# Turning the gates one expert earlier, and a new order of the small steps in the last layer

## The chip, the cores and the metric

The kernel runs on all 8 cores of one Trainium2 chip. The metric is device time in microseconds of the slowest core. Each core takes one batch element (of 2) and every fourth position of its 1024, so 256 tokens in two tiles of 128; the first, recurrent stage is computed by all four cores of a batch element alike.

## The reference

```python
def reference(x, cond, ...):
    x = x + L0_ffn(L0_cond(cond, x, W_z, U_z, C_z, ...), gate_w, w1, b1, w2, b2)
    x = x + L1_ffn(L1_cond(x, cond, weight), w_gate, w_up, w_down)
    return x

# L0_cond: a gated recurrence over 1024 steps; its states h go on
# L0_ffn, a mixture of 14 experts:
probs = softmax(h @ gate_w.T)
top2_p, top2_i = top_k(probs, 2)
w = top2_p / max(top2_p.sum(-1), 1e-10)
hh = gelu(h @ w1[e] + b1[e])                 # for every expert e
moe = sum over the two chosen e of w_e * (hh @ w2[e] + b2[e])
out = clip(h + moe, -100, 100)
# L1_ffn, with ternary weights and activations rounded to integers per token:
gate = silu(bitlinear(x, w_gate)); up = bitlinear(x, w_up)
out = bitlinear(gate * up, w_down)           # scale from max |gate * up| of the token
```

## The kernel before

Every engine has its own program, written out by hand, and runs it in its order; semaphores tie the engines together. There is no planner: the order of the lines in an engine's block is the order of its work.

**Stages.** Up to about 119 us the recurrence is solved by sweeps. From there the logits, the softmax and the choice of the two experts run on VectorE (`chained` lines up to L1253, which writes `gate` and gives `gate_made`), while TensorE computes the first experts. The experts' stage goes to about 204 us, the last layer to the end.

**An expert on TensorE.** All 14 experts are computed for all 256 tokens. The products are made of float16 high and low parts. `up(e, half)` (L515) is half of the product with the first matrix, 12 matmuls; `down(e)` (L527) is the product with the second, 16 matmuls on the high part of the hidden values and 8 on the low part. The loop at L587 runs `down(e)`, then `up(e + 2, 0)` and `up(e + 2, 1)`; the up products of experts 0 and 1 and `turn_states` (L565), which puts the states into the bank `p_base`, stand in front of it. `down(e)` waits for the low half of its matrix (`lo_made`), for the hidden values (`hid32_made`), and for `acc_made` at 2(e - 1): both accumulations of expert e - 2 must have read the bank that it overwrites. `turn_gates` (L559) transposes the gates, `base` (L571) adds gates times `b2` to `p_base`. `weight_sums` (L508) follows `down(8)` and waits for six `magnitudes`.

**ScalarE.** `hidden(e)` (L810) is the gelu (L818) and the float16 high part (L823), in two halves, and waits for VectorE's low part of expert e - 1. `high(e, which)` (L802, L808) splits weights. Between `high(3, 0)` and `hidden(2)` it squares the rows for the last layer's norm (L837). The copy `gateT` (L848) stands behind `hidden(2)`.

**VectorE.** `hidden_low(e)` (L1216, L1220) and `low(e, which)` (L1222, L1224) make low parts; `accumulate(e)` (L1281, L1286) adds gate times the down product, once for each tile. The loop at L1294 runs `hidden_low(e + 1)`, `low(e + 1, 1)`, `low(e + 3, 0)`, then `accumulate(e)`; for e = 1 the copy of the base out of PSUM (L1302) and `accumulate(0)` stand in front of `accumulate(1)`. For e from 2 to 7 a `magnitudes` (L1259, L1261) follows.

**DMA.** SyncE's queue loads experts 10 to 13 (L275), each after the low half that sets its buffer free.

**The last layer's tail.** VectorE: `product(t, half)` (L1337, L1341) is gate times up, `steps(t)` (L1344) the maximum of the token (L1347), the step (L1349) and its reciprocal (L1351), `integers(t, half)` (L1353, L1355) takes the rounding constant off. ScalarE rounds tile 0 and the second half of tile 1 (L881); between them stand its copies `turned(0)` and `turned(1)` (L875) of the transposed integers. VectorE rounds the first half of tile 1 (L1369) and makes the last copy (L1376). TensorE, for each tile: two `keep_busy` matmuls before tile 1 (L327), four transposes for each half (L641) when `hq_made` allows, eight matmuls (L650) that wait for the copies. In front of tile 0 stand five and six further `keep_busy` matmuls, the six released by tile 0's reciprocal. L1380 scales and adds the result for each tile.

Of the kernel before, what the change touches and what calls it, by code (L numbers as in the profile page):

```python
# [5 lines left out]
P = 128  # L6
NB, T, D = 2, 1024, 256
KD = D // P
NE, FF = 14, 512
# [5 lines left out]
TOK = T // RES  # L15
NT = TOK // P
# [33 lines left out]
ALU, ACT = mybir.AluOpType, mybir.ActivationFunctionType  # L50
# [7 lines left out]
def build(nc, a):  # L58
    ctx = ExitStack()
    with ctx:  # L60
# [95 lines left out]
        acc, x1 = (cut(room, 5648 + i * 512, NT * D).rearrange("p (n d) -> p n d", n=NT) for i in range(2))  # L156
        mix_pair = cut(room, 6672, 1024).rearrange("p (i c) -> p i c", i=2)
        mix_y, mix_sq = (mix_pair[:, i].rearrange("p (k c) -> p k c", k=KD) for i in range(2))
        gateT = cut(room, 7696, TOK)[0:NE]
# [29 lines left out]
        p_small, p_base = banks[6], banks[7]  # L189
# [131 lines left out]
        def _(pe):  # L321
# [193 lines left out]
            def up(e, half):  # L515
                if half == 0 and e > 1:
                    pe.wait_ge(s["lo_made"], done_at[e, 0])
                if e > 1:
                    pe.wait_ge(s["hid32_made"], 2 * (e - 2) + half + 1)
                for f in (2 * half, 2 * half + 1):  # L520
                    for i, (part, states) in enumerate(((0, hT_hi), (1, hT_hi), (0, hT_lo))):
                        for k in range(KD):
                            last = mm(p_up[e % 2][half][:, f % 2 * TOK:(f % 2 + 1) * TOK], w1_part(e, part)[:, k, f * P:(f + 1) * P],  # L523
                                      states[:, k], start=(i + k == 0), stop=(i == 2 and k == KD - 1), skip_group_check=True)
                last.then_inc(s["up_made"], 1)
# [20 lines left out]
            def last_down():  # L546

                e = NE - 1
                w2 = w_raw(e, 1).rearrange("p (k c) -> p k c", k=KF)
                pe.wait_ge(ld_e[e], 16)  # L550
                pe.wait_ge(s["acc_made"], NT * (e - 1))
                pe.wait_ge(s["gelu_made"], KF * NE)
                for t in range(NT):
                    for f in range(KF):
                        last = mm(p_dn(e, t), hid[:, f, t * P:(t + 1) * P], w2[:, f], start=(f == 0), stop=(f == KF - 1),
                                  skip_group_check=True)
                    last.then_inc(s["dn_made"], 1)
# [29 lines left out]
            for e in range(NE):  # L587
                if e == NE - 1:
                    last_down()
                    break  # L590
                down(e)
                if e == 8:
                    weight_sums()
                if e == 1:
                    turn_gates()
                if e + 2 < NE:
                    up(e + 2, 0)
                if e == 1:
                    base()
                if e + 2 < NE:  # L600
                    up(e + 2, 1)

            pe.wait_ge(s["mix_chain"], KD)
            for k in range(KD):
# [29 lines left out]
            for t in range(NT):  # L634
# [8 lines left out]
                for k in range(KI):  # L643
                    if k % (KI // 2) == 0:
                        half = k // (KI // 2)
# [8 lines left out]
        def _(act):  # L654
            A = nc.scalar.activation
# [182 lines left out]
            def sign(i):  # L838
# [2 lines left out]
                act.wait_ge(s["pool_chain"], 6)  # L841
                A(l1_q[:, i], l1_raw[:, i], ACT.Sign, bias=round_down[:]).then_inc(s["wq_made"], 1)

            for e in range(2, NE):
                hidden(e)
                if e == 2:
                    act.wait_ge(s["gateT_made"], 1)
                    A(gateT, p_small[0:NE, P:P + TOK], ACT.Copy).then_inc(s["gateT_copied"], 1)  # L848
                if e < NE - 1:
                    high(e, 1)  # L850
                if e + 2 < NE:
                    high(e + 2, 0)
                if e == NE - 2:
                    sign(0)
# [33 lines left out]
        def _(dve):  # L888
            V = nc.vector
# [391 lines left out]
            def accumulate(e):  # L1281
                for t in range(NT):
                    dve.wait_ge(s["dn_made"], NT * e + (t + 1 if e == NE - 1 else NT))
                    if e:
                        dve.wait_ge(s["acc_made"], NT * (e - 1) + t + 1)
                    V.scalar_tensor_tensor(out=acc[:, t], in0=p_dn(e, t), scalar=(gate_dn if e < NE - 1 else gate)[:, t, e:e + 1], in1=acc[:, t],  # L1286
                                           op0=ALU.mult, op1=ALU.add).then_inc(s["acc_made"], 1)
                    if e == NE - 1:
                        dve.wait_ge(s["acc_made"], NT * e + t + 1)
                        V.tensor_scalar(acc[:, t], acc[:, t], -100.0, 100.0, ALU.max, ALU.min).then_inc(s["clip_made"], 1)  # L1290
                        dve.wait_ge(s["clip_made"], t + 1)
                        V.tensor_tensor(x1[:, t], x_res[:, t], acc[:, t], ALU.add).then_inc(s["x1_made"], 1)

            for e in range(1, NE):  # L1294
                if e + 1 < NE - 1:
                    hidden_low(e + 1)
                    low(e + 1, 1)
                if e + 3 < NE:
                    low(e + 3, 0)
                if e == 1:  # L1300
                    dve.wait_ge(s["base_made"], 1)
                    V.tensor_copy(acc.rearrange("p n d -> p (n d)"), p_base[:, 0:NT * D]).then_inc(s["base_taken"], 1)  # L1302
                    dve.wait_ge(s["base_taken"], 1)
                    accumulate(0)
                accumulate(e)

                if 2 <= e <= 7:
                    magnitudes((e - 2) // 2, e % 2)
                if e == 8:
                    weight_scales()  # L1310
                if 8 <= e <= 11:
                    rounded((e - 8) // 2, e % 2)
                if e == 12:
                    rounded(2, 0)
                    rounded(2, 1)
# [25 lines left out]
                V.scalar_tensor_tensor(out=sg[:, t, c], in0=p_ffn_up[t][half][:], scalar=u_step[:, t:t + 1], in1=sg[:, t, c],  # L1341
                                       op0=ALU.mult, op1=ALU.mult).then_inc(s["hh_made"], 1)

            def steps(t):  # L1344
                one = slice(t, t + 1)
                dve.wait_ge(s["hh_made"], 2 * t + 2)
                V.tensor_reduce(h_max[:, one], sg[:, t], X, ALU.max, apply_absolute_value=True).then_inc(s["h_chain"], 1)  # L1347
                dve.wait_ge(s["h_chain"], 3 * t + 1)
                V.tensor_scalar(h_step[:, one], h_max[:, one], 1e-5, 1.0 / 127.0, ALU.max, ALU.mult).then_inc(s["h_chain"], 1)  # L1349
                dve.wait_ge(s["h_chain"], 3 * t + 2)  # L1350
                V.reciprocal(h_inv[:, one], h_step[:, one]).then_inc(s["h_chain"], 1)  # L1351

            def integers(t, half):  # L1353
                c = slice(half * 512, (half + 1) * 512)
                V.tensor_scalar(hq[:, t, c], hr[:, t, c], ROUND, 127.0, ALU.subtract, ALU.min).then_inc(s["hq_made"], 1)  # L1355

            dve.wait_ge(s["steps_made"], 2)
            product(0, 0)
            product(0, 1)
            steps(0)  # L1360
            product(1, 0)
            product(1, 1)
            for half in range(2):
                dve.wait_ge(s["hr_made"], half + 1)
                integers(0, half)
            steps(1)

            dve.wait_ge(s["h_chain"], 3 * NT)
            V.tensor_scalar(hr[:, 1, 0:512], sg[:, 1, 0:512], h_inv[:, 1:2], ROUND, ALU.mult, ALU.add).then_inc(s["hr_own"], 1)  # L1369
# [72 lines left out]
```

## Time and profile before

| | us |
|---|---|
| median of 3 runs | 226.69 (226.49 to 226.74) |
| profiled execution | 226.72 |
| its span, core 1 (the slowest) | 225.2 |
| spans of the other cores | 222.1 to 224.3 |
| busy in the span: TensorE, VectorE, ScalarE | 187.3, 186.1, 168.6 |
| granted TensorE clock, mean | 0.977 |

All views are of core 1, in us from the start of its span; spans are some 1.5 us shorter than the device time. Records of TensorE overlap each other, since a matmul starts before the modelled end of the one in front of it. Idle time in square brackets is that in front of an instruction, with what released it.

### The profile page before, as it was taken

What the parts mean: (1) busy time and instruction counts of PE and PEld (TensorE: products, weight loads), DVE (VectorE), ACT (ScalarE), POOL (GpSimd) and SP (SyncE); (2) the same over time, 40 slices, a digit from 0 to 9 for tenths busy, and PEclk for the clock granted to TensorE, in tenths of its full rate; (3) what the DMA queues carried; (4) which work ended last, traced back from release to release, by engine and by line L of the source; (5) the groups of instructions that cost most, each with busy time, mean ns of one, the idle gap of its engine ahead of it and who ended that gap; (6) DMA issues with size and microseconds to landing.
All of it is one profiled execution on the core that took longest, in us unless ns stands there. A gap on an engine that the chain in (4) does not pass through costs nothing.

```text
span 225.2 us, 4594 instructions; the slowest of 8 cores (222.1 to 225.2 us)
## 1 busy us (share of the span) xinstructions
PE 187.3 (83%) x1409; PEld 141.8 (63%) x1409; DVE 186.1 (83%) x357; ACT 168.6 (75%) x312; POOL 9.0 (4%) x26
## 2 busy tenths in 40 slices
PE   0186789997899996777846999699999999998873
PEld 0064466665788873434425788588888888885332
DVE  0369979999968899999995575979999999867593
ACT  2348878887889888777673987959999979876651
POOL 7000000000000000000001204000000000000000
PEclk9999999999999999999985699999999999999999
DMA  4999980000088000000000799653510000000001
GB/s 117 283 304 351 342 298 22 0 4 0 3 234 325 4 1 0 0 3 0 0 0 0 236 284 370 237 186 109 210 63 0 0 3 0 4 0 1 0 3 47
DMA packets 4515, 22.77 MB, mean 101 GB/s; under 512 B 894, under 2 KB 1292, under 8 KB 2316
## 3 DMA queue, kind: packets, MB, share of 16 engines
q1 hardware_dynamic: 4348, 22.47, 30.2%
q8 instruction: 12, 0.20, 0.3%
q14 instruction: 11, 0.09, 0.1%
q10 hardware_dynamic: 144, 0.01, 0.0%
HBM read 22.21 MB, written 0.26 MB: 100 GB/s over the span
## 4 chain that ended last, share of the span: by engine, by line
PE 55%; DVE 18%; issue 13%; ACT 8%; DMA 3%; DVEq 1%; ACTq 0%
PE bank L336 17%; PE bank L523 16%; PE bank L537 10%; PE bank L542 5%; PE bank L331 3%; DVE room L1080 3%; DMA head<-in_first 3%; DVE room L1159 2%; DVE room L1092 2%; DVE room L1347 1%; DVE w_split_sb L1224 1%; DVE room L1286 1%; DVE main L1341 1%; ACT keep L673 1%; ACT room L679 1%
## 5 line engine op out<-in xcount | busy, mean ns | idle before, releaser
L336 PE MATMUL bank<-parts 128*128 128x256 f16 x192 | 28.9, 308 | 13.8 <-ACT parts L667 9.9
L717 ACT ACTIVATE room<-bank,vb_act 128x256 f32<-128x256 f32 x72 | 30.2, 477 | 10.9 <-PE bank L336 10.4
L523 PE MATMUL bank<-hT_hi,w_split_sb 128*128 128x256 f16 x224 | 35.6, 284 | 0.0
L336 PEld LDWEIGHTS bank<-parts 128*128 128x128 f16 x192 | 20.7, 111 | 18.8 <-issue 14.9
L818 ACT ACTIVATE room<-bank,b_sb 128x256 f32<-128x256 f32 x56 | 23.1, 466 | 7.6 <-PE bank L523 6.2
L537 PE MATMUL bank<-w_split_sb,room 128*128 128x256 f16 x208 | 24.8, 272 | 1.9 <-DVE room L1286 1.9
L331 PE MATMUL bank<-pre,ident_in 128*128 128x512 f16 x72 | 23.6, 382 | 2.2 <-DVE room L1092 2.2
L523 PEld LDWEIGHTS bank<-hT_hi,w_split_sb 128*128 128x128 f16 x224 | 22.8, 103 | 3.8 <-issue 0.5
L336 PE MATMUL bank<-room,parts 128*128 128x256 f16 x144 | 21.5, 272 | 3.3 <-DVE room L1165 3.3
L336 PE MATMUL bank<-state,parts 128*128 128x256 f16 x160 | 22.8, 273 | 0.8 <-ACT state L764 0.8
L537 PEld LDWEIGHTS bank<-w_split_sb,room 128*128 128x128 f16 x208 | 20.1, 98 | 4.7 <-issue 2.2
L523 PE MATMUL bank<-hT_lo,w_split_sb 128*128 128x256 f16 x112 | 22.4, 283 | 0.0
L336 PEld LDWEIGHTS bank<-room,parts 128*128 128x128 f16 x144 | 13.4, 97 | 13.0 <-issue 6.9
L1220 DVE TENSOR_TENSOR room<-room 128x1024 f16<-128x1024 f32 x13 | 15.8, 1219 | 6.3 <-ACT room L823 6.1
L1224 DVE SCALAR_TENSOR_TENSOR w_split_sb<-main,w_split_sb 128x1024 f16<-128x1024 f32 x16 | 19.1, 1216 | 0.4 <-ACT w_split_sb L808 0.2
L336 PEld LDWEIGHTS bank<-state,parts 128*128 128x128 f16 x160 | 15.6, 98 | 5.7 <-issue 1.3
L823 ACT ACTIVATE room<-room 128x512 f16<-128x512 f32 x26 | 16.4, 631 | 2.7 <-ACT room L818 0.4
L808 ACT ACTIVATE w_split_sb<-main 128x1024 f16<-128x1024 f32 x16 | 16.3, 1041 | 0.0
L975 DVE TENSOR_TENSOR_SCAN state<-keep,taken 128x515 f16<-128x515 f16 x12 | 14.7, 1226 | 0.0
L1080 DVE TENSOR_TENSOR_SCAN room<-room 128x515 f32<-128x515 f32 x12 | 14.7, 1222 | 0.0
L1286 DVE SCALAR_TENSOR_TENSOR room<-bank,room 128x256 f32<-128x256 f32 x28 | 12.2, 474 | 2.1 <-PE bank L542 1.9
L542 PE MATMUL bank<-w_split_sb,room 128*128 128x256 f16 x104 | 13.5, 273 | 0.0
(200 smaller groups left out, 320.6 us busy)
## 6 DMA issues: line engine op xcount, KB each, us to landing
main<-in_w SPq DMA_DIRECT2D x10, 1024.0 KB, 12.3
head<-in_w SPq DMA_DIRECT2D x4, 1024.0 KB, 8.2
head<-in_first SPq DMA_DIRECT2D x2, 768.0 KB, 9.8
head<-in_first SPq DMA_DIRECT2D x2, 512.0 KB, 9.6
pre<-in_wgT SPq DMA_DIRECT2D x1, 1024.0 KB, 13.4
pre<-in_wuT SPq DMA_DIRECT2D x1, 1024.0 KB, 14.0
pre<-in_wdT SPq DMA_DIRECT2D x1, 1024.0 KB, 17.2
head<-in_uw SPq DMA_DIRECT2D x1, 768.0 KB, 13.0
```

The source lines that it names most:

```text
L331: mm(sums(gt, n)[:], weights[:], pre[:, part, gt, n % NBL], start=(part == pieces[0]), stop=True, skip_group_check=True)
L336: last = mm(sum_m(gt, n, m), weights[:, gt, k, m * P:(m + 1) * P], values[:, k], start=(first and k + m == 0), stop=True, skip_group_check ...
L523: last = mm(p_up[e % 2][half][:, f % 2 * TOK:(f % 2 + 1) * TOK], w1_part(e, part)[:, k, f * P:(f + 1) * P], states[:, k], start=(i + k == ...
L537: mm(p_dn(e, t), hid_hi[:, e % 2, f, t * P:(t + 1) * P], w2_part(e, part)[:, f], start=(t + part + f == 0), stop=True, skip_group_check=True)
L542: last = mm(p_dn(e, t), hid_lo[:, e % 2, f, t * P:(t + 1) * P], w2_part(e, 0)[:, f], start=False, stop=True, skip_group_check=True)
L717: last = A(values[:, n % of, m], sum_m(gt, n, m), ACT.Tanh, bias=vb_act[:, gt * KD + m:gt * KD + m + 1], scale=0.5 / SUM_SCALE)
L808: A(w_part(e, which, 0), w_raw(e, which), ACT.Copy, scale=W_SCALE).then_inc(s["hi_made"], 1)
L818: A(hid[:, f], p_up[e % 2][half][:, f % 2 * TOK:(f % 2 + 1) * TOK], ACT.Gelu, bias=b1_sb[:, e, f:f + 1], scale=1.0 / PRE_SCALE).then_inc(s ...
L823: A(hid_hi[:, e % 2, 2 * half:2 * half + 2], hid[:, 2 * half:2 * half + 2], ACT.Copy).then_inc(s["hid32_made"], 1)
L1080: scan_ = V.tensor_tensor_scan(flat(state32[:, n % NBL])[:, 0:SPAN], flat(keep[:, n % 3])[:, 0:SPAN], flat(taken[:, n % 2])[:, 0:SPAN], 0. ...
L1220: V.tensor_tensor(hid_lo[:, e % 2], hid, hid_hi[:, e % 2], ALU.subtract).then_inc(s["hid_made"], 1)
L1224: V.scalar_tensor_tensor(out=w_part(e, which, 1), in0=w_raw(e, which), scalar=W_SCALE, in1=w_part(e, which, 0), op0=ALU.mult, op1=ALU.subt ...
```

## The change

Two things. On TensorE `turn_gates` and `base` move from the pass of the loop for expert 1 to that for expert 0: the gates are turned between `up(2, 0)` and `up(2, 1)`, and `base` follows `up(2, 1)`, ahead of `down(1)`. ScalarE's copy of the turned gates moves ahead of `hidden(2)`. VectorE's copy of the base and `accumulate(0)` move ahead of the loop, so ahead of `hidden_low(2)`, `low(2, 1)` and `low(4, 0)`; `accumulate(1)` keeps its place.

In the last layer's tail the maximum of tile 1 comes directly after its products, `integers(0, 0)` stands between the maximum and the step, `integers(0, 1)` between the step and the reciprocal. The arithmetic is the same, and so are the numbers of instructions.

```diff
--- before.py
+++ after.py
@@ -591,14 +591,14 @@
                 down(e)
                 if e == 8:
                     weight_sums()
-                if e == 1:
+                if e + 2 < NE:
+                    up(e + 2, 0)
+                if e == 0:
                     turn_gates()
                 if e + 2 < NE:
-                    up(e + 2, 0)
-                if e == 1:
+                    up(e + 2, 1)
+                if e == 0:
                     base()
-                if e + 2 < NE:
-                    up(e + 2, 1)
 
             pe.wait_ge(s["mix_chain"], KD)
             for k in range(KD):
@@ -841,11 +841,10 @@
                 act.wait_ge(s["pool_chain"], 6)
                 A(l1_q[:, i], l1_raw[:, i], ACT.Sign, bias=round_down[:]).then_inc(s["wq_made"], 1)
 
+            act.wait_ge(s["gateT_made"], 1)
+            A(gateT, p_small[0:NE, P:P + TOK], ACT.Copy).then_inc(s["gateT_copied"], 1)
             for e in range(2, NE):
                 hidden(e)
-                if e == 2:
-                    act.wait_ge(s["gateT_made"], 1)
-                    A(gateT, p_small[0:NE, P:P + TOK], ACT.Copy).then_inc(s["gateT_copied"], 1)
                 if e < NE - 1:
                     high(e, 1)
                 if e + 2 < NE:
@@ -1291,17 +1290,16 @@
                         dve.wait_ge(s["clip_made"], t + 1)
                         V.tensor_tensor(x1[:, t], x_res[:, t], acc[:, t], ALU.add).then_inc(s["x1_made"], 1)
 
+            dve.wait_ge(s["base_made"], 1)
+            V.tensor_copy(acc.rearrange("p n d -> p (n d)"), p_base[:, 0:NT * D]).then_inc(s["base_taken"], 1)
+            dve.wait_ge(s["base_taken"], 1)
+            accumulate(0)
             for e in range(1, NE):
                 if e + 1 < NE - 1:
                     hidden_low(e + 1)
                     low(e + 1, 1)
                 if e + 3 < NE:
                     low(e + 3, 0)
-                if e == 1:
-                    dve.wait_ge(s["base_made"], 1)
-                    V.tensor_copy(acc.rearrange("p n d -> p (n d)"), p_base[:, 0:NT * D]).then_inc(s["base_taken"], 1)
-                    dve.wait_ge(s["base_taken"], 1)
-                    accumulate(0)
                 accumulate(e)
 
                 if 2 <= e <= 7:
@@ -1341,12 +1339,16 @@
                 V.scalar_tensor_tensor(out=sg[:, t, c], in0=p_ffn_up[t][half][:], scalar=u_step[:, t:t + 1], in1=sg[:, t, c],
                                        op0=ALU.mult, op1=ALU.mult).then_inc(s["hh_made"], 1)
 
-            def steps(t):
+            def steps(t, between=None):
                 one = slice(t, t + 1)
                 dve.wait_ge(s["hh_made"], 2 * t + 2)
                 V.tensor_reduce(h_max[:, one], sg[:, t], X, ALU.max, apply_absolute_value=True).then_inc(s["h_chain"], 1)
+                if between:
+                    between(0)
                 dve.wait_ge(s["h_chain"], 3 * t + 1)
                 V.tensor_scalar(h_step[:, one], h_max[:, one], 1e-5, 1.0 / 127.0, ALU.max, ALU.mult).then_inc(s["h_chain"], 1)
+                if between:
+                    between(1)
                 dve.wait_ge(s["h_chain"], 3 * t + 2)
                 V.reciprocal(h_inv[:, one], h_step[:, one]).then_inc(s["h_chain"], 1)
 
@@ -1360,10 +1362,8 @@
             steps(0)
             product(1, 0)
             product(1, 1)
-            for half in range(2):
-                dve.wait_ge(s["hr_made"], half + 1)
-                integers(0, half)
-            steps(1)
+
+            steps(1, between=lambda half: (dve.wait_ge(s["hr_made"], half + 1), integers(0, half)))
 
             dve.wait_ge(s["h_chain"], 3 * NT)
             V.tensor_scalar(hr[:, 1, 0:512], sg[:, 1, 0:512], h_inv[:, 1:2], ROUND, ALU.mult, ALU.add).then_inc(s["hr_own"], 1)
```

## Rows read from the trace of the kernel before

**Rows 1.** Chain that ended last, 126 to 150 us: start, duration, what.
```profile
141.68 1.22 DVE w_split_sb L1224
142.89 0.61 DVE room L1302
...
144.08 0.48 DVE room L1286
```

**Rows 2.** Timeline, 125 to 155 us: start, duration, engine, line, operation, shapes, count, idle before.
```profile
133.88 0.19 DVE L1253 TENSOR_TENSOR room<-room 128x28 f32<-128x28 f32 x1
...
135.91 0.84 ACT L818 ACTIVATE room<-bank,b_sb 128x256 f32<-128x256 f32 x2 [0.84 <-DVE room L1220]
136.01 1.91 PE L537 MATMUL bank<-w_split_sb,room 128*128 128x256 f16 x16
...
138.63 0.38 PE L562 MATMUL bank<-ident,room 128*14 128x128 f32 x2
...
139.10 1.23 DVE L1220 TENSOR_TENSOR room<-room 128x1024 f16<-128x1024 f32 x1 [2.20 <-ACT room L823]
139.11 0.38 ACT L848 ACTIVATE room<-bank 14x256 f32<-14x256 f32 x1 [0.19 <-PE bank L562]
...
140.25 1.13 PE L575 MATMUL bank<-b_sb,room 14*128 14x256 f32 x4
...
143.68 1.66 DVE L1286 SCALAR_TENSOR_TENSOR room<-bank,room 128x256 f32<-128x256 f32 x4 [0.18 <-DVE room L1302]
143.94 0.63 ACT L823 ACTIVATE room<-room 128x512 f16<-128x512 f32 x1
...
144.70 1.91 PE L537 MATMUL bank<-w_split_sb,room 128*128 128x256 f16 x16 [1.91 <-DVE room L1286]
145.26 1.22 DVE L1220 TENSOR_TENSOR room<-room 128x1024 f16<-128x1024 f32 x1
...
152.18 1.23 DVE L1220 TENSOR_TENSOR room<-room 128x1024 f16<-128x1024 f32 x1 [1.53 <-ACT room L823]
```

**Rows 3.** Windows: length, busy time (instructions) of each engine, granted clock, DMA share, GB/s.
```profile
117.00:118.00 1.00, 0.00 (x0) 0.03 (x1) 0.84 (x7) 0.62 (x2) 0.00 (x0) 0.54 0.00 0
126.00:127.00 1.00, 1.00 (x6) 0.71 (x5) 0.68 (x4) 0.91 (x3) 0.00 (x0) 0.50 1.05 393
128.00:129.00 1.00, 1.00 (x11) 0.90 (x10) 0.01 (x1) 0.91 (x3) 0.00 (x0) 1.00 1.05 246
```

**Rows 4.** Timeline of the last layer's tail, 199 to 226 us.
```profile
215.16 1.41 DVE L1341 SCALAR_TENSOR_TENSOR main<-bank,room,main 128x512 f32<-128x512 f32 x2
...
216.49 0.82 DVE L1355 TENSOR_SCALAR main<-main 128x512 bf16<-128x512 f32 x2
...
217.22 1.21 DVE L1347 TENSOR_REDUCE room<-main 128x1 f32<-128x1024 f32 x1
...
217.53 1.09 ACT L875 ACTIVATE main<-bank 128x512 bf16<-128x512 bf16 x2 [0.76 <-PE bank L641]
...
218.27 1.08 PE L650 MATMUL bank<-parts,main 128*128 128x256 bf16 x8 [0.44 <-ACT main L875]
...
218.79 0.16 DVE L1351 RECIPROCAL room<-room 128x1 f32<-128x1 f32 x1
219.05 0.81 ACT L881 ACTIVATE main<-main,round_up,room 128x512 f32<-128x512 f32 x1 [0.44 <-DVE room L1351]
...
219.19 0.59 PE L327 MATMUL bank<-parts,ident_bf 128*128 128x512 bf16 x2
...
220.23 0.72 PE L641 MATMUL bank<-ident_bf,main 128*128 128x128 bf16 x8 [0.44 <-DVE main L1355]
220.71 0.60 ACT L875 ACTIVATE main<-bank 128x512 bf16<-128x512 bf16 x1 [0.84 <-PE bank L641]
...
221.45 1.03 PE L650 MATMUL bank<-parts,main 128*128 128x256 bf16 x8 [0.51 <-ACT main L875]
...
222.59 0.48 DVE L1380 SCALAR_TENSOR_TENSOR main<-bank,room 128x256 f32<-128x256 f32 x1 [0.72 <-PE bank L650]
```

## The prediction

> **What bounds the kernel now.** All times are of core 1, the slowest, in us from its span's start. I read the chain of waits first, then the timeline of the two stretches that the diff touches, then the clock by windows. From 129 to 201 us the chain is almost nothing but TensorE matmuls of the experts, so this stage is TensorE-bound, with one break: TensorE has finished expert 3's up product and expert 2's down product may not start. The chain goes through VectorE there: the copy of the base (L1302), then accumulate(0) (L1286), then the down product at 144.70 [rows 1]. TensorE's records show 1.91 us of idle time in front of it [rows 2]. A matmul's record overlaps the next: 24 matmuls take 2.62 us (136.01 to 138.63), 0.109 each, while one record is about 0.27 long (1.91 for 16, less 15 steps) [rows 2]. So TensorE could have gone on 0.16 before the last record's end of 142.79, at 142.63, and the hole is worth 2.07 us.
>
> The last layer, from 210 us, is not TensorE-bound. It is a chain over VectorE, TensorE and ScalarE, and each hand-over counts [rows 4].
>
> **The expert part: what is late now.** Nothing in the base is late by itself. The gates exist at 134.07, they are turned only at 138.63 and copied at 139.11, and base() ends at 141.38 (140.25 + 1.13). VectorE then still has the low halves of expert 2's second and expert 4's first matrix in front of the copy, since the copy stands behind them in its program; it starts at 142.89 in the chain [rows 1, 2].
>
> **What moves.** (a) turn_gates goes behind up(2, 0), at 134.70 (136.01 less the 12 matmuls of up(2, 1)). The gates' last operation ends at 134.07 (133.88 + 0.19), so TensorE waits for nothing, with 0.6 to spare. It takes 0.22, two matmuls of 0.109. up(2, 1) comes that much later, to 136.23, and ScalarE needs it only after the first half of expert 2's activations, at 137.4 (135.91 + 0.84 + 0.63, the two kinds of records there); no cost.
> (b) ScalarE's gateT copy goes ahead of hidden(2). It started 0.48 after the first turn matmul (138.63 to 139.11) and lasts 0.38: now 135.18 to 135.56. ScalarE idles there for 0.84, until 135.91, waiting for VectorE's L1220; the copy is hidden by that wait, with 0.35 to spare [rows 2]. If that cover were gone, it would cost at most 0.38 of ScalarE, and that is behind nobody's last wait.
> (c) base() goes behind up(2, 1): TensorE reaches it at 136.01 + 0.22 = 136.23, when the gates are already copied. It ends at 137.36. It moves the same 1.1 us of TensorE work in front of down(1) that was behind it, so down(1) comes 1.3 later and up(3, 1) ends when it did.
> (d) VectorE's copy and accumulate(0). VectorE waits for base_made with hidden_low(2) queued behind. It is idle anyway: 2.20 us in front of L1220 at 139.10 [rows 2]. New: copy from about 137.5 (0.68), 0.2 for its semaphore, and two accumulations at a spacing of 0.40 (1.66 for four of 0.47): VectorE is free for hidden_low(2) at about 139.2, against 139.10 before, so 0.1 late. low(2, 1) then ends near 141.5, and TensorE asks for it at 142.63: 1.1 to spare. ScalarE's split for it no longer has the gateT copy in front and is 0.4 earlier.
>
> **The sum of this part.** At 142.63 TensorE finds acc_made, lo_made and hid32_made all there; the down product starts there. Gain 2.07 at most. What is late next? TensorE stays in front only if VectorE follows. Later on VectorE runs back to back. Its slack is the 1.53 us in front of L1220 at 152.18. It needs 2.07 now. It gets 1.53 plus what it gains before: expert 3's hidden_low waits for ScalarE's record that ends at 144.57 (143.94 + 0.63), plus 0.17, so 144.75 against 145.26, 0.51 earlier [rows 2]. That is 2.04 of 2.07: VectorE is within 0.03 of being the bound. I take **2.04**, bounds 1.8 and 2.07: the low end if each of the moved VectorE operations slips by 0.1. SP's loads of experts 10 to 13 are released by the low halves; low(2, 1) keeps its time and the later ones are earlier by what TensorE gains, so no transfer is newly late.
>
> **The last layer.** Before, VectorE ran products(1, ·) to 216.57, both integer steps of tile 0 from 216.49, the maximum of tile 1 from 217.22 (1.21), the two small steps, and tile 1's reciprocal ended at 218.95; ScalarE's rounding of the last quarter followed at 219.05 [rows 4]. After, the maximum comes first: it must wait for the product just made, 0.1 (as between 218.95 and 219.05), so 216.67 to 217.88. Integers (0, 0) overlap its end by 0.09 (as 217.31 to 217.22): 217.80 to 218.22. The small step, then integers (0, 1), 218.25 to 218.67, then the reciprocal, to 218.75. What is removed: two semaphore gaps of 0.1 and the work's place, 0.2 of VectorE in all. What is added: tile 0's integers are late, the first by 1.31 (216.91 to 218.22), the second by 1.36 (217.31 to 218.67), because the 1.21 us maximum is now in front of both.
>
> Who waits for them? TensorE turns them, ScalarE copies, TensorE multiplies tile 0, runs two keep_busy matmuls, and only then turns tile 1: all in program order. ScalarE's first copy came 0.62 after the first integers (216.91 to 217.53), so 218.84; the second by its spacing of 0.49 at 219.33, ended 219.93 (0.60 each) [rows 4]. keep_busy came 0.57 after that end (218.62 to 219.19), now 220.50; two matmuls of 512 columns take 0.43 (four steps of 0.109): tile 1's turn starts at 220.93, against 220.23. It had waited for its integers; now these are there at 219.9, and it waits for TensorE's queue instead. **+0.70.** The rest follows unchanged: ScalarE's copy 220.71 to 221.41, the down product 221.45 to 222.15, the last operation 222.59 to 223.29 [rows 4]. A second branch: ScalarE's rounding stands behind its two copies, so it starts at 219.84 (0.1 before the second copy's end) instead of 219.05 and lasts 0.81; integers (1, 1) end at 221.2 (0.14 for the hand-over, 0.42), turned and copied by VectorE at 222.3; the down product wants that half at 222.6, four matmuls behind 222.15, so this branch has 0.2 to spare. Bounds: +0.5 (both integer steps closer to the maximum's end than I count), +0.9 (no overlap between VectorE operations). The Trainium skill, "VectorE: DVE Perf Modes", section "The DRAIN you can't avoid", says that leaving out the semaphores between chained operations saves nothing; by that rule the 0.2 of VectorE is not even won, and the part costs about +0.9. The trace speaks against it here: an unwaited operation starts 0.09 before the end of its forerunner, a waited one 0.1 after it.
>
> **Sum**: -2.04 + 0.70 = -1.34, against the profiled execution's 226.72, whose span is 225.2 with 1.5 around it; that gives 225.38. That run is 0.03 above the median of 226.69, so the forecast is **225.35**. Its own range is 225.1 (2.07 and 0.5) to 225.8 (1.8 and 0.9).
>
> **Rivals.** (1) The tail costs little: the 0.2 of VectorE counts and the queue behind the integers has slack that I miss. For: TensorE idles in several places there. Against: the counts above, link by link. Tail 0 to +0.4: 224.6 to 225.0. Chance 0.09.
> (2) The expert part is given back: VectorE, back to back after 152, takes over. It decides if VectorE slips by more than 0.03 before 150; a slip of 0.5 (one more operation of the size of L1286) leaves 225.85. For: the thin margin. Against: every operation ahead of it is earlier or equal. Chance 0.08.
> (3) The clock falls in the tail, which ends slower than before. Rows: TensorE's granted clock went from 1.00 to 0.54 of full, then 0.50 (1.2 GHz for 2.4), in the microseconds at 117 with TensorE idle between short bursts, and six matmuls ran in a microsecond where eleven did later [rows 3]. The change makes such a place: between the last keep_busy of tile 0's maximum (about 216.76) and tile 0's turn, 1.6 us idle instead of 0.3, then short bursts to 220. At 1.2 GHz each step costs 0.109 more per 256 columns: the second half of tile 0's down product 0.44, keep_busy 0.43, tile 1's turn 0.22, its down product 0.87: 1.96, and 2.2 if tile 0's turn is in it. Net +0.65 to +0.85: 227.3 to 227.5. It decides if the clock falls before 220.1 on this scale; later than 220.9 only 1.1 is lost, 226.4. The Trainium skill, "TensorE: Matmul & The Clock Gate", section "What's actually happening", says that the default state is throttled and activity releases it; the fall in an idle stretch agrees, and by that rule alone the tail would be at risk. Chance 0.15, of which 0.06 before 220.1.
> (4) The change doesn't do what it says: a semaphore keeps the gates late. The gates' end at 134.07 speaks against it; under 0.01, not counted.
>
> **How the numbers follow.** Forecast 0.68; rivals 0.09, 0.08, 0.15. A measurement of this kernel tells 0.2%, 0.45 us, from no change: limits 226.24 and 227.14. Faster: 0.68 + 0.09 + 0.08 + 0.02 = 0.87. Same: 0.07. Slower: 0.06. The range of 8 in 10 takes the forecast, most of (1), (2) up to a slip of 0.6, and leaves out nearly all of (3): 224.8 to 226.05.
>
> **What would show it.** Right: no idle time in front of expert 2's down product; the gateT copy inside ScalarE's wait before hidden(2); VectorE's wait for base ahead of hidden_low(2); the stretch from there to the last down product some 2.0 shorter from the logits; in the tail the first L875 copy near 2.6 after the end of products(1, ·), no wait of TensorE for tile 1's integers, and the time from that end to the last operation 0.7 longer. Wrong: a new wait in front of weight_sums beyond 0.2 to 0.3; a clock below 1.00 in the last 8 us; ScalarE's second copy less than 1 us later than before.

## The result and the profile after

The changed kernel takes 225.88 us in the median of 13 runs (225.45 to 227.06), the kernel before 226.74 beside it. The ratio is 0.9964, 95% interval 0.9949 to 0.9979: 0.8 us faster, 0.5 to 1.15. The forecast was 225.35 (224.8 to 226.05). The median lies in that range, but the forecast step of 1.34 us lies outside the interval of the step that was measured; 0.5 us are missing. Some executions below were disturbed, 10 us and more longer with a low clock on some cores; times are medians of the undisturbed ones, and where no time or ratio stands, the reading rests on the undisturbed cores of the profiled execution.

The profiled execution took 226.62, and its slowest core is now core 6 with a span of 225.0 (before: core 1, 225.2). So the two are not to be laid over each other by time of day; the stretches are what compares. First the timeline of core 6 in the experts' stage: start, duration, engine, line, operation, shapes, count, and in brackets the idle time in front.

```profile
134.63 0.38 PE L562 MATMUL bank<-ident,room 128*14 128x128 f32 x2
...
135.11 0.37 ACT L845 ACTIVATE room<-bank 14x256 f32<-14x256 f32 x1
...
135.84 0.84 ACT L818 ACTIVATE room<-bank,b_sb 128x256 f32<-128x256 f32 x2 [0.35 <-DVE room L1219]
...
136.26 1.13 PE L575 MATMUL bank<-b_sb,room 14*128 14x256 f32 x4
...
137.49 0.69 DVE L1294 COPY room<-bank 128x512 f32<-128x512 f32 x1 [0.67 <-PE bank L575]
...
139.16 1.22 DVE L1219 TENSOR_TENSOR room<-room 128x1024 f16<-128x1024 f32 x1
...
142.56 1.91 PE L537 MATMUL bank<-w_split_sb,room 128*128 128x256 f16 x16
...
144.81 1.23 DVE L1219 TENSOR_TENSOR room<-room 128x1024 f16<-128x1024 f32 x1 [1.38 <-ACT room L823]
```

And the two VectorE operations around 150 us, from the timeline of the same core:

```profile
149.01 1.21 DVE L1260 TENSOR_REDUCE room<-pre 128x1 f32<-128x1024 f32 x1
...
150.13 1.22 DVE L1219 TENSOR_TENSOR room<-room 128x1024 f16<-128x1024 f32 x1
```

Against [rows 2]: the gates are turned at 134.63 and copied from 135.11 to 135.48, inside ScalarE's wait, which ends at 135.84. VectorE waits 0.67 for base and then has the copy behind it before hidden_low(2) at 139.16. There is no idle time any more in front of expert 2's down product at 142.56; it was 1.91. VectorE's room in front of hidden_low(4) is gone too: it was 1.53 at 152.18, and now that operation, at 150.13, starts 0.09 before the end of the one in front of it. VectorE has 1.38 of idle time one expert earlier instead, in front of hidden_low(3) at 144.81.

The last layer's tail on core 6, to be read against [rows 4]:

```profile
213.10 1.41 DVE L1339 SCALAR_TENSOR_TENSOR main<-bank,room,main 128x512 f32<-128x512 f32 x2
...
214.62 1.22 DVE L1345 TENSOR_REDUCE room<-main 128x1 f32<-128x1024 f32 x1
215.75 0.42 DVE L1357 TENSOR_SCALAR main<-main 128x512 bf16<-128x512 f32 x1
...
216.32 0.78 PE L641 MATMUL bank<-ident_bf,main 128*128 128x128 bf16 x8 [1.62 <-DVE main L1357]
...
216.80 1.09 ACT L874 ACTIVATE main<-bank 128x512 bf16<-128x512 bf16 x2 [2.08 <-PE bank L641]
...
217.54 1.19 PE L650 MATMUL bank<-parts,main 128*128 128x256 bf16 x8 [0.45 <-ACT main L874]
217.77 0.81 ACT L880 ACTIVATE main<-main,round_up,room 128x512 f32<-128x512 f32 x1
...
218.52 1.06 PE L327 MATMUL bank<-parts,ident_bf 128*128 128x512 bf16 x2
...
219.38 1.06 PE L641 MATMUL bank<-ident_bf,main 128*128 128x128 bf16 x8
...
220.11 0.60 ACT L874 ACTIVATE main<-bank 128x512 bf16<-128x512 bf16 x1 [1.53 <-PE bank L641]
...
220.85 1.48 PE L650 MATMUL bank<-parts,main 128*128 128x256 bf16 x8 [0.41 <-ACT main L874]
...
222.43 0.48 DVE L1380 SCALAR_TENSOR_TENSOR main<-bank,room 128x256 f32<-128x256 f32 x1 [1.07 <-PE bank L650]
```

The same tail on core 3 of the same execution:

```profile
218.57 0.59 PE L327 MATMUL bank<-parts,ident_bf 128*128 128x512 bf16 x2
...
219.00 0.75 PE L641 MATMUL bank<-ident_bf,main 128*128 128x128 bf16 x8
...
220.23 1.03 PE L650 MATMUL bank<-parts,main 128*128 128x256 bf16 x8 [0.47 <-ACT main L874]
...
221.37 0.48 DVE L1380 SCALAR_TENSOR_TENSOR main<-bank,room 128x256 f32<-128x256 f32 x1 [0.69 <-PE bank L650]
```

From the first product of tile 1 to the last operation it was 7.43 us before (215.16 to 222.59), and 7.42 or 7.43 on every core. Now it is 8.15 on core 3 (213.22 to 221.37) and 8.16 on cores 1, 2 and 4, but 9.33 on core 6 (213.10 to 222.43) and 9.30 to 9.33 on cores 0, 5 and 7. What parts the two kinds is the clock. Windows of one microsecond on core 6: length, TensorE busy (instructions), granted clock, DMA share, GB/s:

```profile
215.00:216.00 1.00, 0.00 (x0) 1.00 0.00 0
216.00:217.00 1.00, 0.67 (x8) 1.00 0.00 0
217.00:218.00 1.00, 0.56 (x6) 1.00 0.00 0
218.00:219.00 1.00, 1.00 (x8) 0.69 0.06 16
219.00:220.00 1.00, 1.00 (x8) 0.50 0.00 0
220.00:221.00 1.00, 0.59 (x6) 0.50 0.00 0
221.00:222.00 1.00, 1.00 (x7) 0.60 0.00 0
222.00:223.00 1.00, 0.33 (x3) 1.00 0.38 131
```

The same windows on core 3, one of those with 8.15:

```profile
215.00:216.00 1.00, 0.00 (x0) 1.00 0.00 0
216.00:217.00 1.00, 0.56 (x8) 1.00 0.00 0
217.00:218.00 1.00, 0.56 (x8) 1.00 0.00 0
218.00:219.00 1.00, 1.00 (x9) 1.00 0.08 16
```

Up to 218 the clock of core 6 is full; then it is half, 1.2 GHz for 2.4, and full again before 222. In front stand 215 to 216 without a matmul, 216 to 217 with 0.67 and 217 to 218 with 0.56 of its time busy. The two keep_busy matmuls last 1.06 together where core 3 shows 0.59. But core 3 goes through the same idle stretch and the same bursts, and its clock stays full. So the stretch alone doesn't decide which core falls, and no run here shows what does.

### The profile page after: what moved, and what is told of

Read it like the earlier page. It is cut to its first block, busy times and chain, and to the rows that moved or that the text cites. A ratio compares the mean times of both kernels' runs of the same rounds, so it can differ in the third digit from the quotient of the medians.

```text
span 225.0 us, 4594 instructions; the slowest of 8 cores (221.1 to 225.0 us)
## 1 busy us (share of the span) xinstructions
PE 186.2 (83%) x1409; PEld 141.3 (63%) x1409; DVE 185.9 (83%) x357; ACT 168.1 (75%) x312; POOL 9.0 (4%) x26
## 4 chain that ended last, share of the span: by engine, by line
PE 55%; DVE 16%; issue 14%; ACT 8%; DMA 4%; DVEq 1%; ACTq 0%; SPq 0%
PE bank L336 19%; PE bank L523 14%; PE bank L537 9%; PE bank L542 5%; DMA head<-in_first 4%; PE bank L331 4%; DVE room L1079 3%; DVE room L1158 2%; DVE room L1091 2%; ACT room L818 1%; PE bank L650 1%; DVE main L1339 1%; PE bank L418 1%; DVE room L1285 1%; ACT keep L673 1%
## 5 line engine op out<-in xcount | busy, mean ns | idle before, releaser
L336 PE MATMUL bank<-parts 128*128 128x256 f16 x192 | 26.4, 290 | 13.6 <-ACT parts L667 8.5
L523 PE MATMUL bank<-hT_hi,w_split_sb 128*128 128x256 f16 x224 | 35.1, 281 | 0.3 <-ACT room L823 0.3
L336 PEld LDWEIGHTS bank<-parts 128*128 128x128 f16 x192 | 19.6, 105 | 17.4 <-issue 14.6
L331 PE MATMUL bank<-pre,ident_in 128*128 128x512 f16 x72 | 24.1, 388 | 2.2 <-DVE room L1091 2.2
L336 PE MATMUL bank<-state,parts 128*128 128x256 f16 x160 | 23.9, 282 | 0.8 <-ACT state L764 0.8
L336 PEld LDWEIGHTS bank<-state,parts 128*128 128x128 f16 x160 | 16.1, 101 | 6.4 <-issue 1.9
```

Source lines behind the costliest of these rows:

```text
L331: mm(sums(gt, n)[:], weights[:], pre[:, part, gt, n % NBL], start=(part == pieces[0]), stop=True, skip_group_check=True)
L336: last = mm(sum_m(gt, n, m), weights[:, gt, k, m * P:(m + 1) * P], values[:, k], start=(first and k + m == 0), stop=True, skip_group_check ...
```

## The experiments

For each profiled execution I took two stretches from each core's timeline: A, from VectorE's first operation on the logits to its first product of the last layer (the experts' stage, in front of the tail), and B, from tile 1's first product to the start of the last operation. A is the mean of the cores; a core counts as fallen where B is at least 1.1 longer than on the others and the clock in that stretch is below 1.00.

| kernel | A | B at full clock | fallen cores | ratio to the kernel before |
|---|---|---|---|---|
| before | 88.47 | 7.43 | 0 of 8 | 1 |
| changed | 86.47 | 8.16 | 4 of 8 | 0.9964 (0.9949 to 0.9979) |
| e1, experts alone | 86.56 | 7.43 | 0 of 8 | 0.9935 (0.992 to 0.995) |
| e2, tail alone | 88.44 | 8.16 | 3 of 8 | 1.0107 (1.0089 to 1.0124) |
| e3, changed, filled | 86.47 | 8.15 | 0 of 8 | 0.9951 (0.9933 to 0.9969) |
| e4, changed again | 86.48 | 8.15 | 2 of 8 | 0.9954 (0.9935 to 0.9973) |
| e5, gates alone | 88.14 | 7.43 | 0 of 8 | none |
| e6, experts and an extra reduction | 87.96 (4 cores) | 7.43 | 0 of 4 | none |
| e7, before and an extra reduction | 88.77 | 7.43 | 0 of 8 | none |
| e8, e3 without two matmuls | 86.57 | 7.92 | 0 of 8 | none |
| e9, only the second half between | 86.53 | 8.11 | 3 of 8 | 0.9958 (0.9939 to 0.9978) |
| e10, e1 again | 86.49 | 7.43 | 0 of 8 | 0.9891 (0.987 to 0.9913) |
| e11, e1 with later weight sums | 86.07 | 7.43 | 0 of 8 | none |
| e12, e11 again | 86.00 | 7.43 | 0 of 8 | 0.9899 (0.9884 to 0.9915) |

**Each part alone.** e1 is the changed kernel with the tail of before:

```diff
-            steps(1, between=lambda half: (dve.wait_ge(s["hr_made"], half + 1), integers(0, half)))
+            for half in range(2):
+                dve.wait_ge(s["hr_made"], half + 1)
+                integers(0, half)
+            steps(1)
```

> The expert part alone, the last layer as before. Theory A (the expert part gives all of its 2.04 us, and the last layer costs the change 0.7 at full clock and more on cores whose clock falls there): 224.7, ratio 0.991, no idle time in front of expert 2's down product, and full clock in the last 8 us on every core. Theory B (VectorE takes part of the expert gain back after 152 us; the clock in the tail is not what the slowest core waits for): 225.2, ratio 0.9935.

225.02 us. A is 1.91 shorter than before, B is 7.43 everywhere, no core falls. e10 is the same kernel on another chip:

> The expert part alone once more, for the interval: 224.9, 1.5 to 2.0 under the kernel before; last layer 7.43 us and full clock on every core.

224.64 us. The two ratios, 0.9935 and 0.9891, have intervals that do not meet: -1.5 us and -2.5 us. So coarse is the comparison of whole times here. The slowest of eight cores sets them, and the moment at which the logits are reached differs from core to core (120.2 to 123.1 in the profile before); that this makes the spread is argued, not shown. The stretch itself gives 1.91 and 1.98, the changed kernel 2.00 and 1.99. This is theory A: the expert part gives nearly all that was counted. Theory B's loss after 152 us isn't there.

e2 is the kernel before with the changed `steps` and its call:

```diff
-            for half in range(2):
-                dve.wait_ge(s["hr_made"], half + 1)
-                integers(0, half)
-            steps(1)
+            steps(1, between=lambda half: (dve.wait_ge(s["hr_made"], half + 1), integers(0, half)))
```

> The last layer's new order alone, the experts as before. Theory A: slower by 0.7 us plus about 0.5, since the clock falls in the tail on some cores and each of those loses some 1.2 more, and the slowest core is often one of them: 227.7 to 228.1, ratio 1.005. Theory B: 0.7 alone, 227.4, ratio 1.003. In the profile the time from the first product of tile 1 to the last operation is 8.16 us at full clock (7.43 before) and 9.3 on a core whose clock falls.

228.55 us, more than either theory: the median is 1.9 us above the 226.61 of the kernel before beside it, and the ratio of 1.0107 makes it 2.4. B is the stretch that was forecast, 8.16 at full clock and 9.33 to 9.56 on the three fallen cores. By the profile the mean core loses 0.73 and 3/8 of some 1.3, 1.2 us together; the whole time loses 1.6 to 2 times that. The profiled execution is the fastest of the six, 226.91. A mean clock of 0.971 or less, which no core in 19 executions of the kernel before shows, stands at 25 of 48 cores here, and at 20 of 104 and 14 of 96 in the two groups of the changed kernel. (It counts too few: core 7 of the profiled changed kernel fell and has 0.977.) In e2 the profiled execution has two such cores and four of the others have 4 to 6; but one of 228.16 has two as well, so this explains the slower executions only in part. Why the tail alone falls more often than in the changed kernel isn't settled; the stretch is the same, but begins 2 us later.

**The clock, filled.** e3 changes one number of the changed kernel:

```diff
             pe.wait_ge(s["h_chain"], 3)
-            keep_busy(6, p_ffn_up[0][0], ident_bf, ternary_weights)
+            keep_busy(13, p_ffn_up[0][0], ident_bf, ternary_weights)
```

> The changed kernel with 13 keep_busy matmuls in place of 6 behind tile 0's reciprocal, to fill TensorE's 1.6 us of idle time in front of tile 0's turn. Theory A: the clock stays full in the tail on every core, 8.16 us from tile 1's first product to the last operation everywhere, time 225.4, about 0.5 below the changed kernel. Theory B: the same time as the changed kernel within 0.1. Both: if the seven matmuls run past 1.6 us they delay tile 0's turn by at most 0.1.

Full clock in B on all 8 cores, 8.15 to 8.16 everywhere. e4 is the changed kernel, on the same chip:

> The changed kernel once more, for a comparison on one chip with the three others. Both theories: 225.9, ratio 0.996; cores split into those with 8.16 us from tile 1's first product to the last operation, and those with 9.3. Theory A: the share of the second kind is between a quarter and two thirds.

Two of eight cores fell, with B 9.31 and 9.32. In time, e3 is 225.30 and e4 225.48: 0.2 apart, within either interval, so the half microsecond that theory A had for it is not shown by the whole times. What is shown is that the idle stretch is needed for the fall: the one edit that fills it ends the falls. No core of e3 has a mean clock under 0.974 in any of its 8 executions (64 cores), where e4 on the same chip has 14 of 96 at 0.971 or less. And a fall costs its core 1.17 us here (9.32 less 8.15).

**Which of the moves in the expert part.** e5 is e1 with VectorE's copy and accumulate(0) put back in front of accumulate(1). TensorE's and ScalarE's moves stay, and the tail is that of before. The edit against e1:

```diff
-            dve.wait_ge(s["base_made"], 1)
-            V.tensor_copy(acc.rearrange("p n d -> p (n d)"), p_base[:, 0:NT * D]).then_inc(s["base_taken"], 1)
-            dve.wait_ge(s["base_taken"], 1)
-            accumulate(0)
             for e in range(1, NE):
...
+                if e == 1:
+                    dve.wait_ge(s["base_made"], 1)
+                    V.tensor_copy(acc.rearrange("p n d -> p (n d)"), p_base[:, 0:NT * D]).then_inc(s["base_taken"], 1)
+                    dve.wait_ge(s["base_taken"], 1)
+                    accumulate(0)
                 accumulate(e)
```

> Only TensorE's and ScalarE's moves of the expert part: gates and base early, but VectorE copies the base and accumulates expert 0 where it did before; the last layer as before. If VectorE's place for the copy is what made the hole: idle time in front of expert 2's down product stays at 1.6 to 1.9 us and the time falls by 0.1 to 0.4 (226.4), since only ScalarE's gate copy leaves the way of expert 2's split. If the late gates made it: the hole goes and the time is 224.7.

Timeline of its slowest core:

```profile
135.56 1.12 PE L575 MATMUL bank<-b_sb,room 14*128 14x256 f32 x4
...
141.74 0.68 DVE L1301 COPY room<-bank 128x512 f32<-128x512 f32 x1
...
143.63 1.91 PE L537 MATMUL bank<-w_split_sb,room 128*128 128x256 f16 x16 [1.59 <-DVE room L1285]
```

The hole stays, 1.59 of 1.91, although base is done at 136.68 (135.56 + 1.12): the copy waits in VectorE's queue until 141.74. A is 0.33 shorter than before. So 1.67 of the 2.00 us come only with VectorE's new order. That this order needs the early gates is argued and not tested: with base ending at 141.38, as before, VectorE would stand in front of hidden_low(2) until then.

**VectorE's room.** e6 is e1 with one more reduction over 1024 columns, e7 the kernel before with the same. The expectations call it a maximum; as the code shows, it is a sum of magnitudes, like the one in front of it:

```diff
                 if 2 <= e <= 7:
                     magnitudes((e - 2) // 2, e % 2)
+                    if e == 2:
+                        V.tensor_reduce(spare[:], l1_raw[:, 0, 0:INNER], X, ALU.add, apply_absolute_value=True)
```

> The expert part alone with one more maximum of 1024 columns (about 1.13 us of VectorE, its result used nowhere) behind the first magnitudes. If VectorE has no room left there, as the trace of the changed kernel says (no idle time in front of the low part that follows): 1.1 slower than the expert part alone, 225.8, with TensorE waiting in front of weight_sums. If VectorE still has the room of 1.5 that it had before: no change, 224.7.

> The kernel before with the same extra maximum. VectorE idled 1.53 us at that place, so it should cost nothing: 226.7, ratio 1.000. If it costs 1.1 here too (227.8), VectorE was already the bound before and the reading of the room is wrong.

Timeline of VectorE, e6 on core 0 (its undisturbed cores are 0, 1, 6 and 7):

```profile
147.36 1.21 DVE L1309 TENSOR_REDUCE spare<-pre 128x1 f32<-128x1024 f32 x1
148.48 1.22 DVE L1220 TENSOR_TENSOR room<-room 128x1024 f16<-128x1024 f32 x1
```

and e7 on its slowest core:

```profile
150.69 1.21 DVE L1311 TENSOR_REDUCE spare<-pre 128x1 f32<-128x1024 f32 x1
152.30 1.23 DVE L1221 TENSOR_TENSOR room<-room 128x1024 f16<-128x1024 f32 x1 [0.40 <-ACT room L824]
```

In e7 the 1.53 us of idle time have become 0.40, and that is what is still to spare: absorbed. In e6 nothing is idle, and A is 1.40 longer than in e1. But e7's A is longer as well, by 0.30, and that is not at this place. It stands at the end of the experts, in e7's timeline:

```profile
205.02 0.29 DVE L1291 TENSOR_SCALAR room<-room 128x256 f32<-128x256 f32 x1
...
205.77 0.43 DVE L1293 TENSOR_TENSOR room<-x_res,room 128x256 f32<-128x256 f32 x1 [0.46 <-DVE room L1291]
```

0.46 of idle time between two operations of which the second waits only for the first; before, the same pair has 205.31 less 205.21 (204.91 + 0.30 in the chain), 0.10. e6 has the same hole, and 0.60 in front of its mix product where 0.24 stood. Taking 0.36 from both: the extra reduction costs nothing before and 1.04 of its 1.13 after. I expected TensorE's wait at weight_sums; it came earlier, 0.77 in front of expert 4's down product (151.19 on core 0 of e6), for the low half of its matrix.

**What tile 1 waits for.** e8 is e3 without the two keep_busy matmuls in front of tile 1:

```diff
-                if t:
-                    keep_busy(2, p_ffn_up[0][1], ident_bf, ternary_weights)
```

> The changed kernel with 13 keep_busy matmuls for 6, and without the two in front of tile 1's turn. If TensorE's queue is what tile 1 waits for: 0.43 less than with them, so 7.73 us from tile 1's first product to the last operation. The other branch (ScalarE's rounding behind its two copies) has 0.2 to spare by my count, so the gain may stop at 0.2 to 0.3: 7.85 to 7.95. If tile 1 waits for its own integers instead: no change, 8.16.

B falls from 8.15 to 7.92 on all eight cores. Timeline of its slowest core:

```profile
219.45 0.38 PE L639 MATMUL bank<-ident_bf,main 128*128 128x128 bf16 x4 [0.41 <-DVE main L1355]
...
219.94 0.42 DVE L1374 COPY main<-bank 128x512 bf16<-128x512 bf16 x1 [0.64 <-PE bank L639]
```

So TensorE's queue was what tile 1 stood in, and 0.43 less work in it gives 0.23, since then the second branch sets the end: the second half's turn waits 0.41 for its integers, which wait for ScalarE's rounding behind its copies.

e9 moves only the second half of tile 0's integers:

```diff
-            steps(1, between=lambda half: (dve.wait_ge(s["hr_made"], half + 1), integers(0, half)))
+            dve.wait_ge(s["hr_made"], 1)
+            integers(0, 0)
+            steps(1, between=lambda step: step and (dve.wait_ge(s["hr_made"], 2), integers(0, 1)))
```

> The changed kernel, but the first half of tile 0's integers stands ahead of tile 1's maximum as before, and only the second half between the small steps. If the cost comes through TensorE's queue, which runs both halves, the down product and two keep_busy matmuls before tile 1's turn, the second half alone sets it: about 8.1 us from tile 1's second product call to the last operation at full clock, nearly the 8.16 of the changed kernel. If each half carries its own share of the delay: 7.8. The clock: TensorE's idle stretch is broken by the first half's turn, so fewer cores fall than in the changed kernel (9 of 24 profiled cores there).

Its slowest core, one of the fallen:

```profile
215.38 0.38 PE L641 MATMUL bank<-ident_bf,main 128*128 128x128 bf16 x4 [0.29 <-DVE main L1357]
...
217.15 0.38 PE L641 MATMUL bank<-ident_bf,main 128*128 128x128 bf16 x4 [1.39 <-DVE main L1357]
...
220.01 1.06 PE L641 MATMUL bank<-ident_bf,main 128*128 128x128 bf16 x8
```

226.3 us, ratio 0.9958. B is 8.11 at full clock on five cores. The first half's turn is back at 1.9 after the product (before: 217.05 less 215.16), the second waits 1.39, and tile 1 stands behind it as before. One late half costs nearly as much as two, 0.68 of 0.73: it is the queue. The clock still fell, on 3 of 8, against 6 of 16 in the two profiles of the changed kernel; breaking the idle stretch once wasn't enough.

**A version that beats both.** In every kernel so far TensorE has a gap in front of weight_sums, which stands behind VectorE's sixth magnitude. e11 is e1 with weight_sums one half product later:

```diff
                 down(e)
-                if e == 8:
-                    weight_sums()
                 if e + 2 < NE:
                     up(e + 2, 0)
+                if e == 8:
+                    weight_sums()
```

> The expert part alone, with weight_sums behind expert 10's first up half instead of in front of it, so that TensorE no longer stands behind VectorE's sixth magnitude. If that wait is real: 0.1 to 0.3 under the expert part alone. If the gap is only the start of the float32 matmuls: no difference.

TensorE's timeline in e10, core 2:

```profile
175.88 1.04 PE L542 MATMUL bank<-w_split_sb,room 128*128 128x256 f16 x8
177.08 0.58 PE L512 MATMUL bank<-room,ones 128*128 128x3 f32 x4 [0.16 <-issue]
177.52 0.60 PE L523 MATMUL bank<-hT_hi,w_split_sb 128*128 128x256 f16 x4
```

and in e11, core 4:

```profile
176.98 1.04 PE L542 MATMUL bank<-w_split_sb,room 128*128 128x256 f16 x8
177.86 0.60 PE L523 MATMUL bank<-hT_hi,w_split_sb 128*128 128x256 f16 x4
...
179.17 0.51 PE L512 MATMUL bank<-room,ones 128*128 128x3 f32 x4
179.53 0.60 PE L523 MATMUL bank<-hT_hi,w_split_sb 128*128 128x256 f16 x4
```

In e10 from the down product's last eight to the next up product it is 1.64 (175.88 to 177.52). In e11 it is 0.88 and the sums take 0.36 where they stand now (179.17 to 179.53), 1.24 together: 0.40 less. A is 0.42 shorter than in e10, more than the 0.1 to 0.3 expected: I had counted only the wait of 0.16, not the time until the next up product starts.

> The expert part alone with the later weight_sums, once more, for an interval against the kernel before: from the logits to the first product of the last layer 86.06 us on the mean core (86.5 with the sums in their old place, 88.5 before), last layer 7.43, so 2.4 to 2.5 under the kernel before: 224.2, ratio 0.989. If the 0.44 seen in the profile belonged to that execution alone: ratio 0.991 and 86.5.

224.32 us (224.13 to 224.50), ratio 0.9899 (0.9884 to 0.9915): 2.3 us under the kernel before, where the changed kernel's ratio is 0.9964. A is 86.00, as in e11 within 0.1. This is the expert part of the change, the tail of before, and the later sums. What the later sums add to e1 is shown by the stretch alone, 0.4 to 0.5: the whole times don't tell it from e10, whose ratio on another chip was 0.9891.

## Why the prediction was right or wrong

**The hole and its closing**: right. The down product starts 9.23 after up(2, 0) (133.33 to 142.56) where it was 11.30 (133.40 to 144.70), which is the 2.07 of the sum; 2.00 are left at the first product of the last layer, where I had 2.04.

**The covers**: right each. The gates' turn cost no wait, the gateT copy lies in ScalarE's wait with 0.36 to spare (0.35 was said), hidden_low(2) is 0.1 late by VectorE's queue, and nothing late follows from it.

**What is late next**: right in its result. VectorE was said to be within 0.03 of being the bound; e6 shows an added 1.13 coming out as 1.04, e7 the same one vanishing before. One link was off: hidden_low(3) was to come 0.51 earlier, and it came 0.38 earlier (144.81 where up(2, 0) starts at 133.33, before 145.26 and 133.40).

**The tail's +0.70**: right in size and way. It is 0.73 on every core with full clock. TensorE turns tile 1 without a wait for its integers, e8 shows the queue and the second branch with its 0.2 to spare, e9 that the second half alone makes nearly all of it. One sign was miscounted: the first copy was to come "near 2.6" after the products' end, but the prediction's own times make it 2.27 (218.84 less 216.57), and 2.29 was measured (216.80 less 214.51). Of the Trainium skill's page "VectorE: DVE Perf Modes", section "The DRAIN you can't avoid", the prediction took the rule that chaining operations without semaphores saves nothing, and from it some 0.9. The section also says that a next operation that is not held starts earlier. Such an earlier start is in the rows: on core 6 the maximum ends at 215.84 and the integers start at 215.75.

**Rival (3), the clock**: this is the step that failed, in its chance and its meaning. I gave 0.15 to "the clock falls in the tail" as if an execution had one clock. It has eight. Over the profiled executions with both halves or one between the small steps (changed, e2, e4, e9) 12 of 32 cores fell; with the tail of before none of 56 on seven profiles, and none of 16 with the idle stretch filled. In 12 of 13 executions of the changed kernel, and in 9 of 12 of e4, at least one core has a mean clock of 0.971 or less. So a fallen core is nearly always there, and the time depends on whether it is among the late ones.

The price was also off: 1.17 instead of 1.96 or more. Counted from tile 1's first product, core 6 is 0.07 behind core 3 at the two keep_busy matmuls, 0.50 at tile 1's turn, 0.74 at its down product and 1.18 at the last operation. So most of the 0.44 for tile 0's down product wasn't lost, as the clock fell later than was priced (218.4 on core 6, some 220.4 on the prediction's scale), and of the 0.87 for tile 1's down product half wasn't lost, as the clock came back within it. I had not allowed for a return.

Put together for a mean core: -2.00, +0.73, and 6/16 of 1.17 for the two profiles of the changed kernel, 0.44, give -0.83, against -0.8 (and -1.0 in e4) measured. That this is the whole of the missing 0.5 us is worked out, not shown by a run: e3, which takes the falls away, gave 225.30 against 225.48, with intervals wider than the difference. And e1, without a fallen core, was 1.5 faster in whole time where its stretch gave 1.9, a gap nearly as large as the one to be explained. That the median lies in the range is in part luck: the range left out nearly all of this rival, which came, and cost less than its price. The rule of the Trainium skill's page "TensorE: Matmul & The Clock Gate" ("What's actually happening"), that the clock is throttled unless activity releases it, agrees with the fallen cores and with e3, and leaves core 3 open, whose clock stayed full through the same stretch; it was weighed right in its direction and too lightly.

**Rivals (1) and (2)**: neither came. The tail's price was 0.73, not less, and of the expert gain of 2.07 all but 0.07 stayed.

## What to carry to other kernels

Where a wait for one engine is filled with other work, ask who consumes that other work and what stands behind the consumer in its queue: here 0.2 us of VectorE's gaps were filled and 0.7 lost, because the filler was what TensorE's in-order queue needed first. Count a clock risk per core and not per execution: with a third of the cores falling, nearly every execution had one, and the slowest core decides. An operation that blocks a bank (here the first accumulation, behind two weight splits) deserves the earliest place that its inputs allow; the gain was 2 us for a reordering without any new work.

## What the runs showed of the hardware that was not expected

The granted clock fell in the tail though TensorE was not idle for long at a time: on core 6 of the changed kernel the longest gap in the tail was 1.62 us, with bursts of 0.56 to 0.67 us busy behind it, and in e9, with no gap above 1.39, three cores fell all the same. On core 6 the clock was half from 218.4 to 221.8 and full again after that, with the work in between in bursts; I had priced a fall as lasting to the end. Cores of one execution fell separately: 2 to 4 of 8, with the same program on all of them.

One instruction added to VectorE's program at 150 us opened a hole of 0.36 us in front of another instruction 55 us later (0.46 instead of 0.10), on all eight cores of e7 and on the four undisturbed ones of e6. It costs about what e5 gained, 0.33. What makes it isn't settled; no kernel here varied it by itself.
